# Two graph-and-expert layers in fp32 on one core: what a routed row carries, how rank one is written, and who prepares the second stage

## The chip, the cores and the metric

The kernel runs on one core of a Trainium2 chip, in one launch. The metric is the device time of a launch in microseconds (us), lower is better. The engines are named as the profile names them: PE is TensorE, PEld its weight loads, DVE VectorE, ACT ScalarE, POOL GpSimd, and SP SyncE, which here only issues DMAs. A difference of about 0.2% (some 4 us) is what a measurement of this kernel can tell from none.

## The reference

64 graphs of 256 nodes with 256 features make 16384 rows ("tokens"). Everything is fp32.

```python
x = x + relu(norm_adj @ (layernorm(x) @ W0 + b0))            # layer 0, graph
x = x + shared_mlp(layernorm(x)) + top2_of_4_experts(...)     # layer 0, experts
x = x + relu(norm_adj1 @ (layernorm(x) @ W1 + b1))            # layer 1, graph
t = layernorm(x)                                              # layer 1, experts
out = x + t                                                   # _moe starts from its tokens
for e in range(8):
    y = gelu(t @ w1[e] + b1[e]) @ w2[e] + b2[e]
    out = out + combine[:, e:e+1] * y                         # two of the eight weights per row are not 0
```

## The kernel before

**Two stages.** Stage A takes the graphs in 32 pairs (512 rows, four tiles of 128) through both graph layers, the first expert layer and the router of the second. Stage B is the second expert layer: 272 tiles of 128 routed rows, two to a unit, 136 units. The first 68 units serve each row's best expert ("rank one", `r == 0`), the other 68 its second best (`r == 1`).

**Stage A** is a software pipeline. `step(k)` holds code for pair `a = k` (graph layer 0), `b = k-1` (experts), `c = k-2` (graph layer 1), `d = k-3` (router), and on POOL `e = k-4` (the scatter `send`). 35 steps run, most inside a loop that is unrolled four times. Each engine has its own program, written in the order in which it shall run; they meet at semaphores. Every fp32 matrix is split in a high part (made by ACT) and a low part (the rest, made by DVE), and `mm3` multiplies them in three passes on PE. So a PE product often waits for a "low" line of DVE: `low` (line 675) makes `hl` and `s2l`, line 924 makes the gated `hl`. Between these, DVE runs `choices`, some 35 small operations on `ch_...` and `rt_...` tiles that pick the experts (lines 736 to 844).

On POOL a step does: the power for norm 2 (line 1096), the sum `xo = x + pay` for pair `d` (line 1129), eight indirect scatters of pair `e` (line 1115), the residual sum into `x` after layer 0's graph part (line 1106, two halves), then more powers and the second residual sum. SP writes `xo` to `out` (line 423) and after it loads the next `x`.

`pay` holds, for each row, 256 normalised values, two expert weights and the row number. `send` scatters `pay` to `routed0` and `routed1` at the places that `idx` gives, sorted by expert.

**The change of stage.** SP's `load_experts` fetches 4 MB of expert weights into `mstage` in four quarters. After its last step ACT copies them to the high parts `w1h` (line 624), and DVE subtracts to get the low parts `w1l` (line 1047). DVE first turns the counts into a table of tiles (`make_table(0)`). SP fills up the end of each expert's list with filler rows (line 432, eight for each rank), waits for all scatters, loads the biases `b1r` (cleared by POOL, line 1144) and then issues the units' loads `g <- routed` (line 447), once DVE has given the eight slots free (`slot_used`).

**Stage B.** For unit `u`, PE turns the hidden rows (`hidden_turned(u)`), runs `first_product(u+1)`, `rows_turned(u+2)` and `second_product(u)`. ACT runs `hidden_high(u)` (line 640), `gelu(u+1)`, `rows_high(u+2)` and `weighted(u)` (line 648), DVE `hidden_low(u)` (line 1059), `select(u)` and `rows_low(u+2)`. POOL then adds the weighted rows into `out` by two indirect DMAs with an addition (line 1151). Bank `6 + u % 2` may be written again when `y_ready` of two units before has come.

Of the kernel before, what the change touches and what calls it, by code (L numbers as in the profile page):

```python
# [16 lines left out]
P = 128  # L17
GRAPHS, N, D = 64, 256, 256
TOK = GRAPHS * N
T = 4  # L20
# [8 lines left out]
ROW = D + 4  # L29
# [63 lines left out]
def build(nc, a, out):  # L93
# [5 lines left out]
    with ctx:  # L99
# [22 lines left out]
        minus_half = keep("minus_half", [P, 16])  # L122
        mask_rows = keep("mask_rows", [P, P])
# [3 lines left out]
        cnt_f = keep("cnt_f", [P, 4 * R])  # L127

# [20 lines left out]
        xT3 = ka("xT3", [P, KD, PT])  # L149
        xo = ka("xo", [P, T, D])  # L150
        pay = [ka(f"pay_{s}", [P, T, ROW]) for s in range(2)]
# [8 lines left out]
        xnB = ka("xnB", [P, T, D])  # L160
        xThB, xTlB = ka("xThB", [P, KD, PT], f32r), ka("xTlB", [P, KD, PT], f32r)
# [18 lines left out]
        idx = [ka(f"idx_{s}", [P, 2, T], i32) for s in range(2)]  # L180
# [16 lines left out]
        wsel = [kc(f"wsel_{u}", [P, UT, 2]) for u in range(U)]  # L197
        isel = [kc(f"isel_{u}", [P, UT, 2], i32) for u in range(U)]
        S = ExitStack()
        keep("leaving", [P, 8 * E1 * P], fp32, S)  # L200
        mstage = keep("mstage", [P, E1 * WC], fp32, S)
        w1h = keep("w1h", [P, E1 * WC], f32r, S)
        B = ExitStack()
        scratch = [[keep(n, [P, NJ, E1], fp32, B) for n in ("ends_before_0", "jumps_0")]]
        B.close()
        w1l = keep("w1l", [P, E1 * WC], f32r, S)
        S.close()
# [7 lines left out]
        scratch.append([kc(n, [P, NJ, E1]) for n in ("ends_before_1", "jumps_1")])  # L215
# [18 lines left out]
        x1_ready, x3_ready, x3_summed = sem("x1_ready"), sem("x3_ready"), sem("x3_summed")  # L234
# [7 lines left out]
        x3_stored = sem("x3_stored")  # L242
# [10 lines left out]
        out_full, y_ready, sel_ready = sem("out_full"), sem("y_ready"), sem("sel_ready")  # L253

        dve_setup, act_steps, a_done, m_clear, b_steps, mb_steps = (sem(n) for n in ("dve_setup", "act_steps", "a_done", "m_clear", "b_steps", "mb_steps"))
# [104 lines left out]
        def _(sp):  # L360
# [48 lines left out]
            def step(k):  # L409
                d, nxt = ago(k, 3), ago(k, -1)  # L410
                if k[1] == 0 and k[2] == STEPS - 1:
                    load_experts()
                if starts(k):
                    if k[1] != 0 or k[2] >= 1:
                        sp.wait_ge(bank_full[BANK["ATg1"]], val(ago(k, 1), USES[BANK["ATg1"]], USE["ATg1"]))
                        hold(sp)
                        sp.wait_ge(deg_ready, val(ago(k, 1), 1, 1))
                        hold(sp)
                    load_adj(nxt)
                if active(d):  # L420
# [3 lines left out]
                if starts(k):  # L424
                    load(nxt)
# [4 lines left out]
            for r in range(2):  # L430
                for row in loaded(mybir.EngineType.SP, cnt_i, r * E1, E1, E1 * CAP):
                    sp.dma_start(routed[r][bass.ds(row, P), :], fillers).then_inc(padded, 16)  # L432
            for s in range(2):
                sp.wait_ge(scattered[s], (PAIRS // 2 + 1) * 2 * T * 16)
            sp.wait_ge(x3_stored, (PAIRS + 1) * 16)
            sp.sem_inc(a_done, 1)
            sp.wait_ge(m_clear, 1)
            sp.wait_ge(mb_kept, 2 * 16)
            for i, row in enumerate((0, LOW_ROW)):
                sp.dma_start(b1r[row:row + 1, :].bitcast(fp32), bias_parts[i].rearrange("(a e) n -> a (e n)", a=1)).then_inc(m_loaded, 16)  # L440
            sp.wait_ge(padded, 2 * R * 16)
# [6 lines left out]

            sp.wait_ge(table_ready, 1)
            over_units(sp, load_unit, lambda: sp.wait_ge(table_ready, 2))  # L450
# [4 lines left out]
        def _(act):  # L455
# [60 lines left out]

            def step(k):
                a, b, c, d, nxt = k, ago(k, 1), ago(k, 2), ago(k, 3), ago(k, -1)
                A, B, C_, D_ = active(a), active(b), active(c), active(d)
                if k[1] == 0 and k[2] == 0:  # L520
# [99 lines left out]
            quarter = E1 // 4  # L620
            for h in range(4):
                act.wait_ge(mw_loaded[h], 16 * 2 * quarter)
                cols = slice(h * quarter * WC, (h + 1) * quarter * WC)
                nc.scalar.activation(w1h[:, cols], mstage[:, cols], ACT.Copy).then_inc(mw_hi, 1)
            act.sem_inc(y_ready, V2)
# [11 lines left out]
            def hidden_high(t, u):  # L637
                n, v = unit_of(t, u), u % V2
# [3 lines left out]
            def weighted(t, u):  # L642
                n, v = unit_of(t, u), u % V2
                act.wait_ge(out_full, n + 1)
                act.wait_ge(sel_ready, n + 1)
                act.wait_ge(returned[u % U], slot_rows(t, u))
                for i in range(UT):
                    ins = nc.scalar.activation(ysb[u % U][:, i, :], ps[6 + v][:, i * D:(i + 1) * D], ACT.Copy, scale=wsel[u % U][:, i, 0:1])  # L648
                ins.then_inc(y_ready, 1)

            def unit(t, u, r):
                hidden_high(t, u)
# [4 lines left out]
                weighted(t, u)  # L657
# [3 lines left out]
            gelu(0, 0, 0)  # L661
            over_units(act, unit)

        @block.vector
        def _(dve):
# [49 lines left out]
            CHOICE_STEPS = 34  # L715

            def choices(b, d, B, D_):
# [102 lines left out]
                if D_:  # L820
# [6 lines left out]
                    after(V.tensor_copy(pay[s][:, :, D + 2:ROW], tok[:, :].unsqueeze(2).to_broadcast([P, T, 2])))  # L827
# [10 lines left out]
                    after(V.tensor_scalar(tok[:, :], tok[:, :], float(PT), None, ALU.add))  # L838
                    yield
# [5 lines left out]
                else:  # L845
                    V.sem_inc(choice_steps, 11)
                    k[0] += 11
# [12 lines left out]

            def step(k):
# [163 lines left out]
            def make_table(r):  # L1025
                ends_before, jumps = scratch[r]
# [16 lines left out]
            quarter = E1 * WC // 4  # L1043
            for h in range(4):
                dve.wait_ge(mw_hi, h + 1)
                cols = slice(h * quarter, (h + 1) * quarter)
                V.tensor_tensor(w1l[:, cols], mstage[:, cols], w1h[:, cols].bitcast(fp32), ALU.subtract).then_inc(mw_ready, 1)

            V.sem_inc(slot_used, U)

# [5 lines left out]
            def hidden_low(t, u):  # L1056
                n, v = unit_of(t, u), u % V2
# [3 lines left out]
            def select(t, u, r):  # L1061
# [3 lines left out]
                V.tensor_copy(isel[q][:, :, 0:1], g[q][:, :, D + 2:D + 3])  # L1065
                V.tensor_copy(wsel[q][:, :, 0:1], g[q][:, :, D + r:D + r + 1]).then_inc(sel_ready, 1)
                dve.wait_ge(sel_ready, n + 1)
                V.sem_inc(slot_used, 1)

            def unit(t, u, r):  # L1070
                hidden_low(t, u)
                select(t, u, r)
                if comes(t, u, 2):
                    rows_low(t, u, 2)

            rows_low(0, 0, 0)
            rows_low(0, 0, 1)
            make_table(1)
            over_units(dve, unit)

        @block.gpsimd
        def _(pool):
# [7 lines left out]
            G.sem_inc(x3_stored, 16)  # L1090
# [17 lines left out]
            def send(n):  # L1108
# [3 lines left out]
                s = slot(n, 2)  # L1112
                for t in range(T):
# [4 lines left out]
            def step(k):  # L1118
# [24 lines left out]
            pool.wait_ge(mask_ready, PAIRS)  # L1143
            G.memset(b1r[:, :].bitcast(fp32), 0.0).then_inc(m_clear, 1)
            send((None, 0, PAIRS - 1))

            def send_back(t, u, r):
                pool.wait_ge(y_ready, unit_of(t, u) + (V2 + 1))
                hold(pool)
                for i in range(UT):  # L1150
                    G.indirect_dma_start(out=out, out_offset=bass.IndirectOffsetOnAxis(ap=isel[u % U][:, i, 0:1], axis=0),  # L1151
                                         in_=ysb[u % U][:, i, :], in_offset=None, bounds_check=TOK - 1, oob_is_err=False,
                                         compute_op=ALU.add).then_inc(returned[u % U], 16)
# [326 lines left out]
```

## Time and profile before

| what | value |
|---|---|
| device time, median of 3 runs | 2151.92 us (2151.62 to 2152.46) |
| the profiled execution | 2147.54 us, of which the span is 2145.7 us |
| PE busy | 91% of the span |
| DVE, ACT, POOL busy | 63%, 58%, 52% |
| mean granted clock | 0.979 |
| stage A, change of stage, stage B | to about 1440 us, to about 1545 us, to the end |

The profiled execution lies 4.4 us (0.2%) below the median, and 1.84 us of it lie outside the span. A busy share is an average over the stages; the waits of PE show what a stage is worth.

### The profile page before, as it was taken

To read this page: it belongs to the slowest core of one execution; us is meant where nothing else is said; L and a number is where in the kernel's file an instruction comes from. 1 tells how busy PE (TensorE), PEld (TensorE's weight loads), DVE (VectorE), ACT (ScalarE), POOL (GpSimd) and SP (SyncE) were. 2 spreads that over 40 slices of the span, in tenths; PEclk is the share of its full clock that TensorE was granted. 3 is DMA by queue.
4 is the path that set the end of the run, shared out by engine and by line. 5 is a ranking of instruction groups with operands and counts; after the bars stand their busy time and mean duration, and the time that the engine had idled before them with its cause. 6 is when DMAs were issued, how large, how long until landed. Compare 5 with 4: busy or idle time off the path is not lost. (4 is left out here: it accounts for less than half of the span.)

```text
span 2145.7 us, 47227 instructions
## 1 busy us (share of the span) xinstructions
PE 1957.5 (91%) x14401; PEld 1818.0 (85%) x14402; DVE 1344.4 (63%) x4469; ACT 1245.4 (58%) x2742; POOL 1111.5 (52%) x959
## 2 busy tenths in 40 slices
PE   2899999999999999999999999996499999999997
PEld 2798888888888888888888888885499999999997
DVE  5677777777777777777777787765633333333332
ACT  3566666566665666556666566653355555555554
POOL 2134445544455444454445544545377767776776
PEclk9999999999999999999999999997699999999999
DMA  5111112111121111211113111114477777677774
GB/s 148 30 31 51 50 51 88 62 51 51 51 94 56 52 50 51 88 62 51 51 51 94 56 50 50 54 47 134 130 120 118 119 118 118 111 121 119 121 116 64
DMA packets 155382, 167.94 MB, mean 78 GB/s; under 512 B 19290, under 2 KB 146848, under 8 KB 155170
## 3 DMA queue, kind: packets, MB, share of 16 engines
q0 software_dynamic: 51776, 67.69, 17.3%
q1 hardware_dynamic: 101828, 96.57, 16.1%
q8 instruction: 105, 1.72, 0.3%
q10 hardware_dynamic: 1568, 1.09, 0.2%
q14 instruction: 105, 0.86, 0.1%
HBM read 76.58 MB, written 90.80 MB: 78 GB/s over the span
## 5 line engine op out<-in xcount | busy, mean ns | idle before, releaser
L1151 POOL DMA_INDIRECT out<-ysb,isel x272 | 421.9, 1551 | 199.4 <-ACT ysb L648 129.0
L1096 POOL TENSOR_TENSOR rs<-vp,minus_half 128x4 f32<-128x4 f32 (+1 forms) x128 | 170.7, 1334 | 665.9 <-DVE vp L697 567.1
L1115 POOL DMA_INDIRECT routed<-pay,idx x256 | 248.5, 971 | 77.1 <-issue 73.7
L1059 DVE TENSOR_TENSOR hTl<-bank,hTh 128x512 fp32r<-128x512 f32 x136 | 94.1, 692 | 246.7 <-ACT hTh L640 246.7
L648 ACT ACTIVATE ysb<-bank,wsel 128x256 f32<-128x256 f32 x272 | 114.4, 472 | 159.5 <-PE bank L1182 159.5
L675 DVE SCALAR_TENSOR_TENSOR hl<-bank,hh 128x512 fp32r<-128x512 f32 x192 | 128.1, 680 | 123.8 <-ACT hh L465 123.7
L1401 PE MATMUL bank<-b1r,ones_r 128*128 x544 | 180.1, 331 | 9.2 <-issue 7.1
L1054 DVE TENSOR_TENSOR gTl<-bank,gTh 128x512 fp32r<-128x512 f32 x136 | 94.1, 692 | 145.1 <-ACT gTh L630 145.1
L688 DVE BATCH_NORM_STATS2 st<-x 128x6 f32<-128x256 f32 x512 | 177.5, 408 | 2.7 <-DMA x<-in_x 2.0
L1181 PE MATMUL bank<-w1l,gTh 128*128 x544 | 154.9, 285 | 0.0
L1182 PE MATMUL bank<-w1h,gTl 128*128 x544 | 154.9, 285 | 0.0
L1180 PE MATMUL bank<-w1h,gTh 128*128 x544 | 154.6, 284 | 0.0
L1181 PE MATMUL bank<-w1l,hTh 128*128 x544 | 154.0, 283 | 0.0
L1180 PE MATMUL bank<-w1h,hTh 128*128 x544 | 153.8, 283 | 0.0
L1182 PE MATMUL bank<-w1h,hTl 128*128 x544 | 153.3, 282 | 0.0
L1182 PE MATMUL bank<-xThB,w0l 128*128 128x512 f32 x384 | 152.3, 397 | 0.0
L1181 PE MATMUL bank<-xTlB,w0h 128*128 128x512 f32 x384 | 152.0, 396 | 0.0
L1180 PE MATMUL bank<-xThB,w0h 128*128 128x512 f32 x384 | 151.4, 394 | 0.0
L465 ACT ACTIVATE hh<-bank 128x512 fp32r<-128x512 f32 x192 | 111.5, 595 | 62.1 <-PE bank L1182 62.0
L635 ACT ACTIVATE hf<-bank 128x512 f32<-128x512 f32 x136 | 81.3, 598 | 110.0 <-PE bank L1182 110.0
L1401 PEld LDWEIGHTS bank<-b1r,ones_r 128*128 128x128 f32 x544 | 103.8, 191 | 16.7 <-issue 16.6
L559 ACT ACTIVATE ch_pr<-ch_w 128x32 f32<-128x32 f32 x34 | 7.8, 230 | 183.6 <-DVE ch_w L793 183.6
(250 smaller groups left out, 7014.4 us busy)
## 6 DMA issues: line engine op xcount, KB each, us to landing
g<-routed SPq DMA_DIRECT2D x272, 130.0 KB, 2.6
out<-xo SPq DMA_DIRECT2D x32, 512.0 KB
adj<-in_adj SPq DMA_DIRECT2D x31, 512.0 KB, 6.7
x<-in_x SPq DMA_DIRECT2D x31, 512.0 KB, 5.4
out<-ysb,isel POOLq DMA_INDIRECT x272, 3.9
routed<-cst SPq DMA_DIRECT2D x32, 130.0 KB, 2.4
routed<-pay,idx POOLq DMA_INDIRECT x256, 3.9
mstage<-in_w SPq DMA_DIRECT2D x16, 256.0 KB, 5.5
```

What stands on the lines that cost most here:

```text
L465: nc.scalar.activation(dst, ps[BANK[job]][:, :], func).then_inc(hi_done[BANK[job]], 1)
L648: ins = nc.scalar.activation(ysb[u % U][:, i, :], ps[6 + v][:, i * D:(i + 1) * D], ACT.Copy, scale=wsel[u % U][:, i, 0:1])
L675: ins = V.scalar_tensor_tensor(out=dst, in0=bank[:, :], scalar=0.0, in1=hi, op0=op, op1=ALU.subtract)
L688: ins = V.bn_stats(st[q][:, t, :], src[:, t, :])
L1054: V.tensor_tensor(gTl[v][:, :], ps[v][:, :], gTh[v][:, :].bitcast(fp32), ALU.subtract).then_inc(gT_lo, 1)
L1096: G.tensor_tensor(rs[q][:, 0:cols], vp[q][:, 0:cols], minus_half[:, 0:cols], ALU.pow).then_inc(pow_ready[q], 1)
L1115: G.indirect_dma_start(out=routed[i], out_offset=bass.IndirectOffsetOnAxis(ap=idx[s][:, i, t:t + 1], axis=0), in_=pay[s][:, t, :], in_offs ...
L1151: G.indirect_dma_start(out=out, out_offset=bass.IndirectOffsetOnAxis(ap=isel[u % U][:, i, 0:1], axis=0), in_=ysb[u % U][:, i, :], in_offse ...
L1180: mm(o, left[0], right[0], start=start, stop=False)
L1181: mm(o, left[0], right[1], start=False, stop=False)
L1182: return mm(o, left[1], right[0], start=False, stop=stop)
L1401: mm(o, ones_r[:, 0:P], b1r[:, bass.ds(e * D + w * E1 * D, D)], start=True, stop=False)
```

## The change

Rows now carry two more numbers, the scale by which the layer norm divided, plus one, and the mean, so that `x + t` can be formed again in stage B as `t * (scale + 1) + mean`. `xo`, its sum on POOL and its 32 stores are gone. A unit of rank one computes `weight * y + mean` in its bank on ACT, adds `t * (scale + 1)` on DVE, and POOL writes the rows plainly; rank two still adds. The weights are split inside the last step of stage A, the biases' tile is cleared by DVE instead of POOL, rank two's fillers and the last pair's rank-two scatters come after those of rank one, and an activation of one column (`warm`) loads the Gelu table early. In a unit ACT and DVE make the next unit's hidden parts ahead of this unit's output.

```diff
-ROW = D + 4
+ROW = D + 5
@@ SP, step and after @@
-                if active(d):
-                    sp.wait_ge(x3_summed, val(d, 1, 1))
-                    hold(sp)
-                    sp.dma_start(out[rows_of(d, PT, PT), :].rearrange("(t p) f -> p t f", p=P), xo[:, :, :]).then_inc(x3_stored, 16)
                 if starts(k):
+                    if active(d):
+                        sp.wait_ge(xn_ready["3"], val(d, 1, 1))
                     load(nxt)
+            fill_up(0)
+            sp.wait_ge(scattered[0], (PAIRS // 2 + 1) * 2 * T * 16)
+            sp.wait_ge(scattered[1], PAIRS // 2 * 2 * T * 16)
+            sp.wait_ge(last_scattered[0], T * 16)
...
+            over_units(sp, load_unit, second_rank)
@@ ACT, step (only the last one) @@
+                if last:
+                    weights_high(0)
+                    weights_high(1)
                 if B or D_:
                     act.wait_ge(shift_ready, val(b, 1, 1))
                     nc.scalar.activation(ch["ex"][:, :, :], ch["key"][:, :, :], ACT.Exp).then_inc(exp_ready, 1)
+                if last:
+                    weights_high(2)
...
+                if last:
+                    weights_high(3)
+                    nc.scalar.activation(warm[:, :], minus_half[:, 0:1], ACT.Gelu)
@@ ACT, unit @@
+                    if r == 0:
+                        ins = nc.scalar.activation(half, half, ACT.Identity, scale=g[q][:, i, D:D + 1], bias=g[q][:, i, D + 4:D + 5])
...
-                hidden_high(t, u)
                 if comes(t, u, 1):
                     gelu(t, u, 1)
                 if comes(t, u, 2):
                     rows_high(t, u, 2)
-                weighted(t, u)
+                if comes(t, u, 1):
+                    hidden_high(t, u, 1)
+                weighted(t, u, r)
@@ DVE, choices @@
-                    after(V.tensor_copy(pay[s][:, :, D + 2:ROW], tok[:, :].unsqueeze(2).to_broadcast([P, T, 2])))
+                    after(V.tensor_copy(pay[s][:, :, D + 2:D + 3], tok[:, :].unsqueeze(2)))
+                    dve.wait_ge(rstd_ready["3"], val(d, 1, 1))
+                    after(V.tensor_tensor(pay[s][:, :, D + 3:D + 4], vp["3"][:, 0:T].unsqueeze(2), rs["3"][:, 0:T].unsqueeze(2), ALU.mult))
+                    after(V.tensor_copy(pay[s][:, :, D + 4:D + 5], mv["3"][:, :, 0:1]))
...
+                    after(V.tensor_scalar(pay[s][:, :, D + 3:D + 4], pay[s][:, :, D + 3:D + 4], 1.0, None, ALU.add))
@@ DVE, start of the last step @@
+                if k[1] == 0 and k[2] == STEPS - 1:
+                    V.memset(b1r[:, :].bitcast(fp32), 0.0).then_inc(b1_clear, 1)
+                    weights_low(0)
@@ DVE, after make_table(0) @@
+            for h in range(1, 4):
+                weights_low(h)
@@ DVE, unit @@
+                dve.wait_ge(y_scaled, n + 1)
+                if r == 0:
+                    for i in range(UT):
+                        ins = V.scalar_tensor_tensor(out=ysb[q][:, i, :], in0=g[q][:, i, 0:D], scalar=g[q][:, i, D + 3:D + 4],
+                                                     in1=ps[6 + u % V2][:, i * D:(i + 1) * D], op0=ALU.mult, op1=ALU.add)
@@ POOL, step and end @@
-                if D_:
-                    pool.wait_ge(xn_ready["3"], val(d, 1, 1))
-                    pool.wait_ge(x3_stored, val(d, 16, 16))
-                    G.tensor_tensor(xo[:, :, :], x[slot(d)][:, :, :], pay[slot(d, 2)][:, :, 0:D], ALU.add).then_inc(x3_summed, 1)
-            G.memset(b1r[:, :].bitcast(fp32), 0.0).then_inc(m_clear, 1)
```

Three places show what this does to the order on an engine. The first is POOL in a step of stage A's loop: the power for norm 2, then what stands ahead of the residual sum `x<-x,xnA`. Before:

```order
L1096 TENSOR_TENSOR rs<-vp,minus_half 128x4
L1098 TENSOR_TENSOR rs<-vp,rs 128x4
L1129 TENSOR_TENSOR xo<-x,pay 128x1024
L1115 DMA routed<-pay,idx 133120x260 x8
L1106 TENSOR_TENSOR x<-x,xnA 128x512 x2
L1096 TENSOR_TENSOR rs<-vp,minus_half 128x12
```

The same place now:

```order
L1135 TENSOR_TENSOR rs<-vp,minus_half 128x4
L1137 TENSOR_TENSOR rs<-vp,rs 128x4
L1160 DMA routed<-pay,idx 133120x261 x8
L1145 TENSOR_TENSOR x<-x,xnA 128x512 x2
L1135 TENSOR_TENSOR rs<-vp,minus_half 128x12
```

The scatters and the residual sum move up by one instruction; nothing else on POOL changes its place in the loop.

The second place is DVE where the last step begins: the statistics of the last pair (`st`, `mv`, `vp`), then `choices` for it, whose first row is the copy to `ch_lg`. Before:

```order
L688 BN_STATS st<-x 128x6 x4
L693 BN_AGGR mv<-st 128x2 x4
L696 TENSOR_SCALAR vp<-mv 128x4
L697 TENSOR_SCALAR vp<-mv 128x4
L746 COPY ch_lg<-bank 128x32
```

Now (the weights land in the tile `w1l` and are split in place):

```order
L706 BN_STATS st<-x 128x6 x4
L711 BN_AGGR mv<-st 128x2 x4
L714 TENSOR_SCALAR vp<-mv 128x4
L715 TENSOR_SCALAR vp<-mv 128x4
L893 MEMSET b1r 128x4096
L887 TENSOR_TENSOR w1l<-w1l,w1h 128x2048
L764 COPY ch_lg<-bank 128x32
```

The clearing of `b1r` and one quarter of the weights' low parts now stand ahead of the last choice; behind the table three quarters are left of four.

The third place is ACT in a unit of rank one. Before, where the bank's rows are weighted into `ysb`:

```order
L640 ACTIVATE hTh<-bank 128x512
L635 ACTIVATE hf<-bank 128x512
L629 REGISTER_ALU
L630 ACTIVATE gTh<-bank 128x512
L648 ACTIVATE ysb<-bank,wsel 128x256 x2
```

Now:

```order
L647 ACTIVATE hf<-bank 128x512
L641 REGISTER_ALU
L642 ACTIVATE gTh<-bank 128x512
L652 ACTIVATE hTh<-bank 128x512
L660 ACTIVATE bank<-bank,g 128x256 x2
```

The next unit's `hTh` moves from behind this unit's output to ahead of it, and the output stays in its bank.

## Rows read from the trace of the kernel before

**Rows 1.** By stretch: us; PE, PEld, DVE, ACT, POOL busy (instructions); granted clock; DMA.
```profile
1000.00:1300.00 300.00, 283.77 (x2011) 257.41 (x2010) 232.65 (x818) 190.00 (x435) 140.03 (x140) 1.00 0.18 57
1830.00:2100.00 270.00, 264.89 (x2217) 261.07 (x2216) 94.19 (x247) 149.03 (x309) 190.52 (x124) 1.00 0.70 118
```

**Rows 2.** Waits of PE over the whole span: us in total, times, longest.
```profile
PE bank L1180 <- DVE s2l L675: 33.6, 28, 1.7
PE bank L1360 <- DVE hl L924: 23.1, 32, 1.0
```

**Rows 3.** Timeline of DVE in one step of stage A: start, duration, idle before.
```profile
1265.30 0.22 DVE L766 SCALAR_TENSOR_TENSOR ch_r<-ch_oh,ch_key 128x64 f32<-128x64 f32 x1
...
1266.28 0.22 DVE L771 TENSOR_TENSOR ch_r<-ch_r,cs_m 128x64 f32<-128x64 f32 x1
...
1268.10 0.69 DVE L675 SCALAR_TENSOR_TENSOR hl<-bank,hh 128x512 fp32r<-128x512 f32 x1 [0.48 <-ACT hh L465]
1268.70 3.10 DVE L782 TENSOR_TENSOR ch_oh<-ch_r,cs_b 128x64 f32<-128x64 f32 x1
...
1271.84 1.35 DVE L688 BATCH_NORM_STATS2 st<-x 128x6 f32<-128x256 f32 x4
...
1274.33 0.68 DVE L675 SCALAR_TENSOR_TENSOR s2l<-bank,s2h 128x512 fp32r<-128x512 f32 x1
```

**Rows 4.** Timeline of POOL in the same step.
```profile
1256.70 2.39 POOL L1129 TENSOR_TENSOR xo<-x,pay 128x1024 f32<-128x1024 f32 x1
1259.27 1.03 POOL L1115 DMA_INDIRECT routed<-pay,idx  x1 [0.17 <-issue]
...
1268.19 0.96 POOL L1115 DMA_INDIRECT routed<-pay,idx  x1 [0.30 <-issue]
1269.17 2.54 POOL L1106 TENSOR_TENSOR x<-x,xnA 128x512 f32<-128x512 f32 x2
```

**Rows 5.** Timeline of DVE in the same step, two small operations of `choices`.
```profile
1281.05 0.18 DVE L826 TENSOR_REDUCE pay<-rt_q 128x4 f32<-128x32 f32 x1
1281.14 0.16 DVE L827 COPY pay<-tok 128x8 f32<-128x8 f32 x1
```

**Rows 6.** Timeline of DVE at the change of stage.
```profile
1497.34 0.19 DVE L746 COPY ch_lg<-bank 128x32 f32<-128x32 f32 x1 [10.84 <-PE bank L1302]
...
1502.43 3.67 DVE L802 TENSOR_SCALAR cs_a<-cs_s 128x8 f32<-128x8 f32 x1
...
1508.52 0.17 DVE L844 CAST idx<-idx_f 128x8 int32<-128x8 f32 x1
...
1518.45 8.89 DVE L1047 TENSOR_TENSOR w1l<-mstage,w1h 128x2048 fp32r<-128x2048 f32 x4
```

**Rows 7.** Timelines of POOL, SP and PE at the change of stage.
```profile
1502.54 3.52 POOL L1144 MEMSET b1r<- 128x4096 f32 x1
...
1511.92 11.93 SPq L432 DMA_DIRECT2D routed<-cst  x16
...
1527.18 56.43 SPq L447 DMA_DIRECT2D g<-routed  x36
...
1529.82 1.08 PE L1383 MATMUL bank<-cst,g 128*128 128x128 f32 x4 [28.10 <-DMA g<-routed]
```

**Rows 8.** Timeline of ACT at the change of stage.
```profile
1493.07 0.60 ACT L515 ACTIVATE xT<-bank 128x512 f32<-128x512 f32 x1 [1.21 <-PE bank L1192]
...
1501.79 7.29 ACT L624 ACTIVATE w1h<-mstage 128x2048 fp32r<-128x2048 f32 x4
```

**Rows 9.** The weights' loads into `mstage`: issue ns, first and last start, landing.
```profile
L407 SPq DMA_DIRECT2D mstage<-in_w x16: 379/469/755, 1482.9 to 1490.9; - x16
...
DMA to landing us min/median/max: 2.9/5.5/6.8
```

**Rows 10.** Timeline of one unit of stage B: DVE and PE.
```profile
1703.63 0.69 DVE L1059 TENSOR_TENSOR hTl<-bank,hTh 128x512 fp32r<-128x512 f32 x1 [1.67 <-ACT hTh L640]
...
1704.54 0.36 PE L1401 MATMUL bank<-b1r,ones_r 128*128 x1
```

More of the change, by code:

```diff
@@ L127, in build @@
         cnt_f = keep("cnt_f", [P, 4 * R])
+        pay = [keep(f"pay_{s}", [P, T, ROW]) for s in range(2)]
+        idx = [keep(f"idx_{s}", [P, 2, T], i32) for s in range(2)]
         stage_stack = ExitStack()
@@ L148, in build @@
         ThY, TlY = ka("ThY", [P, T, D], f32r), ka("TlY", [P, T, D], f32r)
-        xT3 = ka("xT3", [P, KD, PT])
-        xo = ka("xo", [P, T, D])
-        pay = [ka(f"pay_{s}", [P, T, ROW]) for s in range(2)]
+        xnB = ka("xnB", [P, T, D])
+        xThB, xTlB = ka("xThB", [P, KD, PT], f32r), ka("xTlB", [P, KD, PT], f32r)
+        xT3, mixed = ka("xT3", [P, KD, PT]), ka("mixed", [P, T, D])
         x = [ka(f"x_{s}", [P, T, D]) for s in range(RING)]
@@ L179, in build @@
         idx_f = ka("idx_f", [P, 2, T])
-        idx = [ka(f"idx_{s}", [P, 2, T], i32) for s in range(2)]
         A.close()
@@ L214, in build @@
         ysb = [kc(f"ysb_{u}", [P, UT, D]) for u in range(U)]
-        scratch.append([kc(n, [P, NJ, E1]) for n in ("ends_before_1", "jumps_1")])
+        w1l = kc("w1l", [P, E1 * WC], f32r)
+        mstage = w1l[:, :].bitcast(fp32)
+        w1h = kc("w1h", [P, E1 * WC], f32r)
+        scratch = [kc(n, [P, NJ, E1]) for n in ("ends_before", "jumps")]
         C.close()
@@ L241, in build @@
         scattered = [sem(f"scattered{s}") for s in range(2)]
-        x3_stored = sem("x3_stored")
+        last_scattered = [sem(f"last_scattered{r}") for r in range(2)]
         counts_ready, padded, table_ready = sem("counts_ready"), sem("padded"), sem("table_ready")
@@ L515, in router_in, with weights_high @@
                 nc.scalar.activation(xT3[:, i, :], ps[BANK[job]][:, :], ACT.Copy).then_inc(bank_free[BANK[job]], 1)
+            def weights_high(h):
+                quarter = E1 // 4
+                act.wait_ge(mw_loaded[h], 16 * 2 * quarter)
+                cols = slice(h * quarter * WC, (h + 1) * quarter * WC)
+                nc.scalar.activation(w1h[:, cols], mstage[:, cols], ACT.Copy).then_inc(mw_hi, 1)
             def step(k):
@@ L519, in step @@
                 A, B, C_, D_ = active(a), active(b), active(c), active(d)
+                last = k[1] == 0 and k[2] == STEPS - 1
                 if k[1] == 0 and k[2] == 0:
@@ L618, in _ @@
             over_steps(act, step)
[L620 to L625, printed above, removed]
             def rows_high(t, u, later):
@@ L635, in gelu, with hidden_high, weighted @@
                 nc.scalar.activation(hf[v][:, :], ps[2 + v][:, :], ACT.Gelu).then_inc(hf_ready, 1)
-            def hidden_high(t, u):
-                n, v = unit_of(t, u), u % V2
+            def hidden_high(t, u, later):
+                n, v = unit_of(t, u, later), (u + later) % V2
                 act.wait_ge(hidT_full, n + 1)
                 nc.scalar.activation(hTh[v][:, :], ps[4 + v][:, :], ACT.Copy).then_inc(hT_hi, 1)
-            def weighted(t, u):
-                n, v = unit_of(t, u), u % V2
+            def weighted(t, u, r):
+                n, v, q = unit_of(t, u), u % V2, u % U
                 act.wait_ge(out_full, n + 1)
-                act.wait_ge(sel_ready, n + 1)
-                act.wait_ge(returned[u % U], slot_rows(t, u))
                 for i in range(UT):
-                    ins = nc.scalar.activation(ysb[u % U][:, i, :], ps[6 + v][:, i * D:(i + 1) * D], ACT.Copy, scale=wsel[u % U][:, i, 0:1])
-                ins.then_inc(y_ready, 1)
+                    half = ps[6 + v][:, i * D:(i + 1) * D]
+                    if r == 0:
+                        ins = nc.scalar.activation(half, half, ACT.Identity, scale=g[q][:, i, D:D + 1], bias=g[q][:, i, D + 4:D + 5])
+                    else:
+                        if i == 0:
+                            act.wait_ge(returned[q], slot_rows(t, u))
+                        ins = nc.scalar.activation(ysb[q][:, i, :], half, ACT.Copy, scale=g[q][:, i, D + 1:D + 2])
+                ins.then_inc(y_scaled, 1)
             def unit(t, u, r):
-                hidden_high(t, u)
                 if comes(t, u, 1):
@@ L859, in lead_adj, with weights_low @@
                     low(f"ATg{q}", n, flat(ATl, q), flat(ATh, q).bitcast(fp32))
+            def weights_low(h):
+                quarter = E1 * WC // 4
+                dve.wait_ge(mw_hi, h + 1)
+                cols = slice(h * quarter, (h + 1) * quarter)
+                V.tensor_tensor(w1l[:, cols], mstage[:, cols], w1h[:, cols].bitcast(fp32), ALU.subtract).then_inc(mw_ready, 1)
             def step(k):
@@ L1041, in _ @@
             make_table(0)
[L1043 to L1047, printed above, removed]
+            for h in range(1, 4):
+                weights_low(h)
             V.sem_inc(slot_used, U)
+            V.sem_inc(y_ready, V2)
             def rows_low(t, u, later):
@@ L1112, in send @@
                 s = slot(n, 2)
+                if n[1] == 0 and n[2] == PAIRS - 1:
+                    for i in range(2):
+                        for t in range(T):
+                            G.indirect_dma_start(out=routed[i], out_offset=bass.IndirectOffsetOnAxis(ap=idx[s][:, i, t:t + 1], axis=0),
+                                                 in_=pay[s][:, t, :], in_offset=None).then_inc(last_scattered[i], 16)
+                    return
                 for t in range(T):
```

82 lines of the change are left out of this document (42 added, 40 removed).

## The prediction

> **What bounds the kernel now.** I read the table by stretch first. In stage A (1000 to 1300 us) PE is busy for 283.77 of 300 us, in stage B (1830 to 2100 us) for 264.89 of 270 us [rows 1]. So PE sets the time, and a change is worth what it takes out of PE's idle time: some 5% of a stage A of about 1440 us, and 2% of stage B. The reader should see in the same rows that DVE's 232.65 us and POOL's 190.52 us are no bounds.
>
> Next come PE's waits. Two matter, both in stage A and both once in nearly every step: for the low part `s2l`, 33.6 us in 28 waits (1.2 us each), and for the gated `hl` of line 924, 23.1 us in 32 waits (0.72 each) [rows 2]. The question is what makes DVE late there.
>
> The timeline of one step answers for `s2l`. Line 782, a product of two SBUF tiles of 128x64, takes 3.10 us, while line 771, of the same form, takes 0.22 [rows 3]. POOL's row tells why: its residual sum (line 1106) starts at 1269.17 and takes 2.54 us, to 1271.71, and line 782 ends at 1268.70 + 3.10 = 1271.80 [rows 3, 4]. It ends with POOL's sum, and only then do the statistics (line 688, four rows from 1271.84) and `s2l` follow. So about 2.9 us of DVE's step are a block by POOL. Line 782 began 0.47 us before the sum's recorded start, so POOL takes hold at least that early, though not as early as its last scatter's start at 1268.19 [rows 4], when DVE still worked at its usual pace.
>
> [...]
>
> **Stage A, step by step.** The sum `xo` goes: 2.39 us on POOL from 1256.70, the first scatter following at 1259.27 [rows 4]. Without it that scatter starts 0.17 us behind 1256.70, 2.4 us earlier; the eight scatters and the residual sum all move up so, since they wait for nothing but issue. The sum is then recorded at 1266.8 to 1269.3, and holds DVE from 1266.3 or somewhat earlier.
>
> This does not take the block away, it moves it. At 1266.28 DVE stands at line 771, again with two SBUF tiles [rows 3]; it is then held until about 1269.4 in place of line 782. Behind it came 1268.10 - 0.48 - 1266.28 = 1.34 us of work up to the place where DVE waited 0.48 us for ACT's `hh`, of which line 771 itself is about 0.25; then line 675 (0.60 to the next start) and line 782 at its own price of about 0.25 [rows 3]. So the statistics start at 1269.4 + 1.1 + 0.6 + 0.25 = 1271.35 and not at 1271.84. That is 0.5 us gained per step in the wait for `s2l`, not the 2.4 us that POOL gained: DVE's own 0.48 us of waiting is all that the shift uses up.
>
> [...]
>
> The added work: three small operations in `choices` (scale, mean, plus one). Two small ones stand 1281.14 - 1281.05 = 0.09 us apart, and a single one is recorded with 0.16 [rows 5]. So three cost 0.25 us, at most 0.48. They stand behind `s2l` and ahead of the gated `hl`, so they add to that wait in full. SP's 32 stores of `xo` and the next `x`, which no longer waits for them, are off PE's path.
>
> Net per step: 0.5 - 0.25 = 0.25 us; in 28 steps 7 us. Bounds: 0 (a gain of 0.48 eaten by 0.48) and 0.48 x 28 = 13 us (the added operations hide).
>
> **The change of stage.** PE waits 28.10 us for the first unit's rows, to 1529.82 [rows 7]. The chain to it on DVE: line 746 at 1497.34, the last `idx` at 1508.52, the table, then four quarters of `w1l` from 1518.45, 8.89 us; after them `slot_used` lets SP load `g` at 1527.18 [rows 6, 7].
> - Line 802 takes 3.67 us from 1502.43, under POOL's MEMSET of `b1r` (1502.54, 3.52 us) [rows 6, 7]. The MEMSET leaves POOL, so this line falls to its own 0.2: -3.5 us.
> - DVE's MEMSET stands in 10.84 us of idle time ahead of line 746 [rows 6]. I take 3.5 us for it, POOL's price, and nothing for the end; if it should hold up POOL's next power, the choice starts 3.5 us later.
> - The first `w1l` quarter also stands there, but it waits for ACT. ACT's last `xT` copy runs from 1493.07 to 1493.67, then the first `w1h` quarter takes 7.29/4 = 1.82 [rows 8], and DVE's subtraction 8.89/4 = 2.22 [rows 6]: 1497.7 in place of 1497.34, +0.4 us. The loads are issued from 1482.9 to 1490.9 and land within 6.8 us, the first quarter of them long before [rows 9]. On ACT the other quarters follow while it would wait for DVE.
> - The three added operations: +0.25. One quarter fewer behind the table: -2.2.
> - SP's 16 fillers took 11.93 us from 1511.92 [rows 7]; eight take 6, and neither is last there.
>
> Sum: -3.5 + 0.4 + 0.25 - 2.2 = -5 us, bounds -2 and -8. The early Gelu table moves what lay beside PE's work before: 0. Rank two's eight fillers (6 us) fall inside the lead that eight slots of `g` give, 8 x 4.35: 0.
>
> **Stage B.** A unit lasts 270/62 = 4.35 us (POOL's 124 scatters are two per unit); ACT is busy for 149.03/62 = 2.4, DVE for 1.5, POOL for 3.07, PE for 4.27 of it [rows 1]. In rank one DVE gains two passes over 128x256 out of a bank, priced as line 675's 0.69 for 512 columns [rows 3]: 0.7, so 2.2 of 4.35. ACT keeps its five operations. PE took `hTl` 0.2 us after it was done (1703.63 + 0.69 against 1704.54, DVE having waited 1.67 for ACT) [rows 10]; with `hTh` ahead of the output it comes earlier, so PE has more room. The bank is written again only two units later, 8.7 us, and the added passes delay its release by about 1 us. POOL may start a unit's scatter 1 us later, which only the very end shows. I take 0, bounds -3 and +3.
>
> **Sum.** -7 - 5 + 0 = -12: the profiled execution, 2147.54 us, becomes 2135.5. It lies 4.4 below the median of the runs, 2151.92, so the median becomes **2140 us**.
>
> **Rivals.**
> - *Stage A gains nothing* (0.14): the block by POOL lasts as long past line 771 as it did, or the three operations cost their 0.48. For it: 0.25 us per step is a small difference of two terms. Then only -5: 2147.
> - *Slower: POOL's hold reaches one line further up* (0.07). If it begins 1.0 us or more before 1266.3, line 766 at 1265.30 is caught, and all of line 766 to 771 comes behind the sum. The statistics come 1.0 - 0.5 us later than now, +0.25 for the operations: 0.7 x 28 = 20, less 5: 2167. Against it: at 1268.19 DVE was still free, 0.98 before the sum.
> - *Slower: the unit's new order makes PE wait* (0.06): a wait of 0.3 us in each of rank one's 68 units gives +20, less 12: 2160. It decides once the bank's or `hTl`'s margin is below nothing. Against it: PE's idle time there is 0.08 us per unit, and the margins grow.
> - *DVE gets through* (0.07): no two-tile line meets the sum, and the 2.9 us block vanishes. Both waits of PE go, 33.6 + 23.1 = 57, and 5 more: 2090. Against it: line 771 at 1266.28 stands right in the new window.
>
> **How the numbers follow.** The forecast with its bounds has 0.62: -7, -5 and 0 with 0 to -13, -2 to -8 and -3 to +3 give 2128 to 2153. With the first rival the range is 2126 to 2153; both slower rivals and the freed DVE lie outside, 0.20; 0.04 is left for what I have not thought of. About 0.2%, 4.3 us, is what a measurement can tell here. Faster by more: 0.60 of the forecast, half of the first rival and the freed DVE, 0.74. Within it: 0.02, 0.07 and half of the rest, 0.11. Slower: 0.07, 0.06 and 0.02, 0.15.
>
> **What the profile after would show.** Right: POOL's first scatter 0.2 us behind the power, the long DVE line no longer 782 but 771's counterpart, at about 3 us; PE's wait for `s2l` at about 0.7 us and that for `hl` at about 1; a one-quarter subtraction ahead of the last choice; no long line 802; the first `g` some 5 us sooner after the last step; PE in stage B as busy as now. Wrong: a 3 us line at 766's place, or none; PE's wait for `y_ready` or `hTl` in rank one; DVE's MEMSET with POOL's power waiting beside it.

## The result, and the profile after

The changed kernel takes 2098.86 us (2095.54 to 2100.3, four runs) against 2151.77 us for the one before: ratio 0.9759, 95% interval 0.9747 to 0.9771. That is 53 us, where 12 were forecast and the range ended at 2126. The profiled execution of after has a span of 2093.7 us, 52.0 less than before.

I split both spans at three marks that both traces have: the first and the last execution of line 782 (now 800), a two-tile line, which means that both its inputs are SBUF tiles, the first transposes of stage B, and the end.

| stretch | before, us | after, us | difference | forecast |
|---|---|---|---|---|
| start to the first line 782 | 76.5 | 78.9 | +2.4 | 0 |
| first to last line 782 (stage A) | 1424.0 | 1384.9 | -39.1 | -7 |
| last line 782 to PE's first rows of stage B | 29.3 | 23.1 | -6.2 | -5 |
| stage B | 615.9 | 606.8 | -9.1 | 0 |

The table by stretch of the changed kernel, its columns as in [rows 1], shows PE busier in both stages (291.17 of 300 us; 278.38 of 280):

```profile
1000.00:1300.00 300.00, 291.17 (x2069) 265.80 (x2068) 230.32 (x853) 195.40 (x447) 132.24 (x139) 1.00 0.16 51
1500.00:1780.00 280.00, 278.38 (x2338) 274.41 (x2336) 150.87 (x324) 166.11 (x324) 126.01 (x128) 1.00 0.41 124
```

PE's waits over the span, after. Of the two of [rows 2] the one for `s2l` has gone from 33.6 to 4.6 us, the one for the gated `hl` has stayed:

```profile
PE bank L1403 <- DVE hl L955: 22.4, 32, 0.9
PE bank L1223 <- DVE s2l L693: 4.6, 4, 1.6
```

The timeline of DVE in a step of after, and then that of POOL (line 789 was 771, 791 was 773, 800 was 782, 1145 was 1106; before in [rows 3, 4]):

```profile
1276.17 0.23 DVE L789 TENSOR_TENSOR ch_r<-ch_r,cs_m 128x64 f32<-128x64 f32 x1
1276.44 0.23 DVE L791 TENSOR_TENSOR ch_r<-ch_r,cst 128x64 f32<-128x64 f32 x1
...
1278.60 1.18 DVE L800 TENSOR_TENSOR ch_oh<-ch_r,cs_b 128x64 f32<-128x64 f32 x1
...
1279.81 1.35 DVE L706 BATCH_NORM_STATS2 st<-x 128x6 f32<-128x256 f32 x4
```

```profile
1266.45 0.20 POOL L1137 TENSOR_TENSOR rs<-vp,rs 128x4 f32<-128x4 f32 x1
1267.21 1.03 POOL L1160 DMA_INDIRECT routed<-pay,idx  x1 [0.56 <-issue]
...
1276.15 0.96 POOL L1160 DMA_INDIRECT routed<-pay,idx  x1 [0.30 <-issue]
1277.13 2.56 POOL L1145 TENSOR_TENSOR x<-x,xnA 128x512 f32<-128x512 f32 x2
```

Neither line 789 nor 791 is held. Only line 800 is, until the sum ends at 1279.69, and for 1.18 us where it was 3.10. An ordinary step is 42.27 us long and was 44.10. Yet the next rows, of another step of after (DVE's, then POOL's), show how near that is:

```profile
1232.61 3.30 DVE L791 TENSOR_TENSOR ch_r<-ch_r,cst 128x64 f32<-128x64 f32 x1
```

```profile
1233.28 2.54 POOL L1145 TENSOR_TENSOR x<-x,xnA 128x512 f32<-128x512 f32 x2
```

There line 791 began 0.67 us ahead of POOL's sum and was held; in the step above it began 0.69 us ahead and was free.

The change of stage, DVE, after (before in [rows 6]), and PE's first rows:

```profile
1450.25 3.47 DVE L893 MEMSET b1r<- 128x4096 f32 x1 [0.79 <-issue]
1458.45 2.29 DVE L887 TENSOR_TENSOR w1l<-w1l,w1h 128x2048 fp32r<-128x2048 f32 x1 [4.73 <-ACT w1h L524]
...
1465.75 0.17 DVE L820 TENSOR_SCALAR cs_a<-cs_s 128x8 f32<-128x8 f32 x1
...
1478.48 6.69 DVE L887 TENSOR_TENSOR w1l<-w1l,w1h 128x2048 fp32r<-128x2048 f32 x3
```

```profile
1486.89 1.09 PE L1426 MATMUL bank<-cst,g 128*128 128x128 f32 x4 [22.00 <-DMA g<-routed]
```

Line 820 (802 before) is back from 3.67 to 0.17 us, and a quarter of `w1l` stands ahead of the last choice.

In stage B the low hidden part `hTl` is made once in each unit; its third and its 67th execution, before and then after, give the length of a unit: (1830.68 - 1549.46)/64 = 4.394 us, and (1782.98 - 1506.55)/64 = 4.319.

```profile
1549.46 0.69 DVE L1059 TENSOR_TENSOR hTl<-bank,hTh 128x512 fp32r<-128x512 f32 x1 [1.69 <-ACT hTh L640]
1830.68 0.69 DVE L1059 TENSOR_TENSOR hTl<-bank,hTh 128x512 fp32r<-128x512 f32 x1 [1.73 <-ACT hTh L640]
```

```profile
1506.55 0.69 DVE L1088 TENSOR_TENSOR hTl<-bank,hTh 128x512 fp32r<-128x512 f32 x1 [1.36 <-ACT hTh L652]
1782.98 0.69 DVE L1088 TENSOR_TENSOR hTl<-bank,hTh 128x512 fp32r<-128x512 f32 x1 [1.36 <-ACT hTh L652]
```

Rank two gains as much (4.384 to 4.319), though it still scatters with an addition.

### The profile page after: what moved, and what is told of

Read it like the earlier page. It is cut to its first block and busy times, and to the rows that moved or that the text cites. A ratio compares the mean times of both kernels' runs of the same rounds, so it can differ in the third digit from the quotient of the medians.

```text
span 2093.7 us, 47169 instructions
## 1 busy us (share of the span) xinstructions
PE 1947.6 (93%) x14401; PEld 1818.4 (87%) x14402; DVE 1365.5 (65%) x4566; ACT 1255.5 (60%) x2743; POOL 958.1 (46%) x926
## 5 line engine op out<-in xcount | busy, mean ns | idle before, releaser
L1160 POOL DMA_INDIRECT routed<-pay,idx x248 | 242.4, 977 | 88.3 <-issue 88.3
L1195 POOL DMA_INDIRECT out<-ysb,isel x136 | 211.0, 1551 | 81.7 <-DVEq L1105 44.6
L1192 POOL DMA_INDIRECT out<-ysb,isel x136 | 133.9, 984 | 183.4 <-DVE ysb L1098 158.4
L652 ACT ACTIVATE hTh<-bank 128x512 fp32r<-128x512 f32 x136 | 81.3, 597 | 211.6 <-PE bank L1426 209.7
L1145 POOL TENSOR_TENSOR x<-x,xnA 128x512 f32<-128x512 f32 x64 | 81.5, 1299 | 64.3 <-ACT xnA L488 63.7
```

What stands on the lines that cost most here:

```text
L1160: G.indirect_dma_start(out=routed[i], out_offset=bass.IndirectOffsetOnAxis(ap=idx[s][:, i, t:t + 1], axis=0), in_=pay[s][:, t, :], in_offs ...
L1192: G.indirect_dma_start(out=out, out_offset=at, in_=ysb[q][:, i, :], in_offset=None, bounds_check=TOK - 1, oob_is_err=False).then_inc(retur ...
L1195: G.indirect_dma_start(out=out, out_offset=at, in_=ysb[q][:, i, :], in_offset=None, bounds_check=TOK - 1, oob_is_err=False, compute_op=ALU ...
```

## The experiments

Each time is a median, each ratio against the kernel before in the same session, with its interval.

**1. Before without `xo`.** POOL's sum and SP's 32 stores are left out, so that the output lacks `x + t`; SP's next load waits for the norm of `x` instead of the store.

```diff
-                    G.tensor_tensor(xo[:, :, :], x[slot(d)][:, :, :], pay[slot(d, 2)][:, :, 0:D], ALU.add).then_inc(x3_summed, 1)
```

> The kernel before with only the sum xo on POOL and its 32 stores left out (the output lacks x + t); the other parts of the change are not in it. Theory (POOL's residual sum, 2 us earlier, falls where DVE has no line with two SBUF tiles): line 782 falls from 3.1 to about 1.2 us, a step of stage A from 44.1 to about 42.1 us, PE's wait for s2l from 33.6 to under 6 us, the whole 38 to 44 us shorter, about 2110 us. Rival (stage A gained for another reason, such as its order around the last step): under 10 us shorter. Stage B keeps 4.39 us per unit in either case.

2106.1 us, 0.9781 (0.9755 to 0.9807). Line 782 falls to 1.17 us, the step to 42.25, the wait for `s2l` is not among PE's seven largest any more; a unit of stage B stays at 4.39. This one part makes all of stage A's gain: 1384.4 us between the first and the last line 782, 1384.9 in the changed kernel.

**2. After with a sum of that size back**, in two halves, stored nowhere; SP's next load waits for it.

```diff
+                        G.tensor_tensor(xo[:, :, :], x[slot(d)][:, 2 * i:2 * i + 2, :], pay[slot(d, 2)][:, 2 * i:2 * i + 2, 0:D], ALU.add).then_inc(xo_done, 1)
```

> The changed kernel with a sum of xo's size back at its old place on POOL, in two halves into a scratch tile that nothing stores. Theory (place of the residual sum on POOL): DVE's line 800 is blocked for about 3 us again, the step is 44 us or more (44.3 if the three added operations now show), and the time is 36 to 48 us above the changed kernel, 2135 to 2147 us. Rival (the 32 stores of 512 KB, which are still gone, were what cost time): within 5 us of the changed kernel.

2141.59 us, 0.9956 (0.9942 to 0.9970): 43 us lost again. PE's waits of this run:

```profile
PE bank L1232 <- DVE s2l L696: 33.8, 27, 1.6
```

So it was neither the stores nor the DMA traffic, but where the sum puts POOL's next one.

**3. After with the old order in a unit.**

```diff
+                weighted(t, u, r)
                 if comes(t, u, 1):
                     hidden_high(t, u, 1)
-                weighted(t, u, r)
```

and on DVE likewise `finish` ahead of `hidden_low`.

> The changed kernel with the old order in a unit of stage B: ACT makes the next hidden high part behind this unit's output, DVE the next hidden low part behind this unit's finish. Theory (the order gave stage B's 9 us): a unit lasts 4.39 us again in both ranks, the time is 9 to 20 us above the changed kernel, more in rank one, where the two added passes then delay the hidden low part by 0.7 us. Rival (the order is worth nothing, and stage B gained by something else): within 3 us of the changed kernel, 4.32 us per unit.

2148.32 us, 0.9990 (0.9974 to 1.0005). The loss of 49 us is far above what I expected: 5.04 us per unit in rank one, 4.38 in rank two. PE's waits, and DVE in one unit:

```profile
PE bank L1444 <- DVE hTl L1088: 27.9, 65, 1.8
```

```profile
1604.04 0.87 DVE L1098 SCALAR_TENSOR_TENSOR ysb<-g,bank 128x256 f32<-128x256 f32 x2 [1.91 <-ACT bank L660]
1605.08 0.69 DVE L1088 TENSOR_TENSOR hTl<-bank,hTh 128x512 fp32r<-128x512 f32 x1 [0.18 <-DVE ysb L1098]
```

With the output ahead of it, `hTl` comes behind ACT's output and DVE's two passes, and PE waits for it in 61 of rank one's 68 units, 0.43 us on average. That is over half of the 0.72 us that a unit grew; the rest shows as longer busy time of PE and stays open. The new order is what makes the added passes free.

**4. After with line 800 behind the statistics and `s2l`** (one step of `choices` is taken later).

```diff
-                    go()
+                    if i == 0:
+                        go()
...
                     low("S2", b, s2l[:, :], s2h[:, :].bitcast(fp32), ALU.max)
+                go()
                 go()
```

> The changed kernel with DVE's line 800, the next line with two SBUF tiles, put behind the statistics and s2l, when POOL's residual sum is over. Theory (the rest of the block, 1.18 us, still delays DVE's chain to the gated hl): no line of DVE is over 0.3 us there, PE's wait for hl falls from 22 us to under 8, the time is 12 to 24 us below the changed kernel, 2075 to 2087 us. Rival (the wait for hl is set by ACT's chain and not by DVE): hl's wait stays at about 22 us, the time within 4 us of the changed kernel.

2097.64 us, 0.9745 (0.9719 to 0.9771): no gain. Line 800 is free (0.21 us), but the wait for `hl` is 21.8 us. The rival was right; the rows of ACT, DVE and PE in one step show why:

```profile
1295.32 0.69 ACT L481 ACTIVATE ef<-bank,eb 128x512 f32<-128x512 f32 x1 [0.55 <-PE bank L1227]
...
1296.39 1.20 ACT L598 ACTIVATE hh<-bank 128x512 fp32r<-128x512 f32 x2 [0.38 <-DVE bank L953]
```

```profile
1295.66 1.29 DVE L953 TENSOR_TENSOR bank<-bank,ef 128x512 f32<-128x512 f32 x2
1297.02 1.29 DVE L957 TENSOR_TENSOR hl<-bank,hh 128x512 fp32r<-128x512 f32 x2
```

```profile
1297.77 0.39 PE L1405 MATMUL bank<-o_bias,cbT 128*128 128x256 f32 x1 [0.66 <-DVE hl L957]
```

PE's product goes to ACT (`ef`), DVE, ACT (`hh`), DVE (`hl`) and back to PE. Each waits for the one before; DVE's queue is not what is late.

**5. Before, whole, with line 782 moved in the same way.**

> The kernel before, whole, with one thing else: DVE's line 782 stands behind the statistics and s2l and no longer ahead of them; POOL and its sum xo are as they were. Theory (the block by POOL's residual sum is the cost, and xo is only what placed it): no 3 us row of line 782, PE's wait for s2l falls from 33.6 to under 8 us, the step from 44.1 to about 42.3 us, the time 30 to 42 us below the kernel before, 2110 to 2122 us. Rival (POOL must be free of the sum xo for the step to be shorter): within 6 us of the kernel before.

2104.67 us, 0.9771 (0.9744 to 0.9799). `xo` and its stores are all there, and the step is 42.33 us. In 25 steps POOL's sum now holds another line, but later and for less (DVE, then POOL):

```profile
1236.01 1.10 DVE L696 TENSOR_SCALAR vp<-mv 128x4 f32<-128x4 f32 x1
...
1238.11 0.21 DVE L782 TENSOR_TENSOR ch_oh<-ch_r,cs_b 128x64 f32<-128x64 f32 x1
```

```profile
1234.53 2.55 POOL L1108 TENSOR_TENSOR x<-x,xnA 128x512 f32<-128x512 f32 x2
```

One step of `choices` taken later on DVE gives what the removal of `xo` gave.

**6. After with three copies of 128x4 on DVE ahead of line 789**, 0.25 us of work.

```diff
+                for i in range(3):
+                    V.tensor_copy(spare[:, 4 * i:4 * i + 4], tok[:, :])
```

> The changed kernel with three more copies of 128x4 on DVE just ahead of line 789, some 0.25 us of work a step. Theory (POOL's residual sum holds DVE's two-tile lines from 0.68 us ahead of its recorded start, and line 791 now starts 0.69 us ahead of it): line 791 starts about 0.43 us ahead and is held for about 3 us in nearly every step, the step is 43.6 us or more, the time 30 to 50 us above the changed kernel, 2129 to 2149 us. Rival (the copies cost what they last): at most 8 us above the changed kernel.

2132.75 us, 0.9915 (0.9886 to 0.9945): 34 us for 0.25 us of work a step, since the counterpart of line 791 is now held in 21 steps:

```profile
1176.33 3.12 DVE L794 TENSOR_TENSOR ch_r<-ch_r,cst 128x64 f32<-128x64 f32 x1
```

```profile
1176.81 2.55 POOL L1148 TENSOR_TENSOR x<-x,xnA 128x512 f32<-128x512 f32 x2
```

The step is 43.87 us. The gain of the change hangs on a few hundredths of a microsecond.

**7. After with line 800 late and a clearing of 128x256 on POOL (0.33 us) ahead of its sum.**

> The changed kernel with line 800 behind the statistics, as in the run that moved it alone, and a clearing of 128x256 on POOL between the scatters and the residual sum, some 0.3 us. Theory (the few steps of 44 to 45 us there are those in which line 791 or 789 was held, by 0.01 to 0.1 us of margin): no two-tile line of DVE is held any more, five long steps of some 1.6 us net go, 2086 to 2094 us. Rival (the clearing itself takes hold earlier, or the long steps have another cause): 2095 us or more.

2096.25 us, 0.9733 (0.9702 to 0.9765): a miss. Three long steps of 48 us remain. In two of them line 789's counterpart is held for 2.85 us, 0.2 us ahead of the sum, in the third line 791's. What comes first in each of the three is on PE, 18 to 19 us ahead of the held line: PE stood idle for 1.8 to 2.0 us, and 0.5 to 1.3 us after it went on its granted clock fell from 2.4 to 1.2 GHz for 3.4 us (the 0.5 near the end of each row, columns as in [rows 1]):

```profile
356.60:360.00 3.40, 3.40 (x19) 3.40 (x17) 1.44 (x3) 2.04 (x4) 0.00 (x0) 0.51 0.71 183
530.70:534.10 3.40, 3.40 (x19) 3.40 (x17) 1.41 (x3) 2.01 (x4) 0.00 (x0) 0.50 0.85 255
1046.10:1049.50 3.40, 3.40 (x18) 3.40 (x18) 0.08 (x1) 0.94 (x3) 0.00 (x0) 0.51 0.59 168
```

PE's products come late then, and DVE's lines behind them; that this is what brought the lines into the sum is argued from this order, as no run takes the falls away. But every step of 47 us or more, in any of the kernels, has such a fall in it, so the rival (another cause) was right in part.

**8. After without the three added operations** (the rows carry 1.0 as scale and mean).

> The changed kernel without the three added operations in choices (the rows then carry 1.0 as scale and mean, set once). Theory (the wait for the gated hl is the way of PE's own product through ACT and DVE and back, and DVE has room ahead of it): within 4 us of the changed kernel, and the wait for hl stays at 22 us. Rival (they stand ahead of hl and land in its wait, as forecast): 7 us below the changed kernel, about 2092 us, and the wait for hl 7 us shorter.

2098.22 us, 0.9745 (0.9720 to 0.9770), the wait for `hl` 22.1 us: the three cost nothing.

**9. Before with the new order in a unit**, rows, copies and scatter as they were.

> The kernel before with only the new order in a unit of stage B: ACT makes the next hidden high part ahead of this unit's output, DVE the next hidden low part ahead of its copies; rows, scatter and output are those of before. Theory (the order alone makes a unit of either rank shorter by 0.07 us): 4.32 us per unit in both ranks against 4.39, 136 x 0.07 = 9 us below the kernel before, about 2143 us. Rival (what gave it is the row or the copy that went): 4.39 us per unit, within 3 us of the kernel before.

2168.6 us, 1.0086 (1.0069 to 1.0103), the wrong way: 4.52 us per unit in both ranks. ACT's waits over the span tell why:

```profile
ACT ysb L648 <- DVE wsel L1068: 134.7, 135, 1.4
```

ACT's output now waits for the copy `wsel`, 1 us in every unit, since on DVE that stands behind the next `hTl`; all that ACT does next comes late, `gTl` too, and every second or third unit takes 4.7 us. The change has no `wsel`: ACT reads the weight from the row.

**10. After with `b1r` cleared by POOL.**

> The changed kernel with b1r cleared by POOL after its last step again, and not by DVE. Theory (the clearing on POOL holds DVE's line 820 of the last choice): line 820 takes 3.6 us and not 0.2, PE's first rows of stage B come 3.5 us later behind the last choice, the time is 3 to 4 us above the changed kernel, 2102 us. Rival (the wait for SP's fillers and loads is the later one): PE's first rows come at the same distance, no difference.

2104.71 us, 0.9796 (0.9773 to 0.9818). The interval is too wide for a few us; the profile shows it: line 820 takes 2.30 us, not 3.6, and PE's first rows come 28.6 us behind the last choice's start (1489.30 - 1460.73) and not 26.2.

```profile
1465.81 2.30 DVE L820 TENSOR_SCALAR cs_a<-cs_s 128x8 f32<-128x8 f32 x1
```

**11. Before with line 782 late and the new order.**

> The kernel before with line 782 behind the statistics and with the new order in a unit, nothing else: rows, xo, its stores and the adding scatter are those of before. Theory (the change's gain is where two instructions stand, and not what rows carry): 47 and 9 us below the kernel before, 2096 us, within 6 us of the changed kernel in spite of the change of stage as it was. Rival (the two gains overlap, or need the lighter traffic): 2105 us or more.

2123.34 us, 0.9874 (0.9856 to 0.9891). It gains 48 us in stage A (1375.9 us) and loses 19 in stage B (634.6); a unit is 4.51 us, as in run 9.

**12. The same with `select`'s two copies ahead of the next `hTl`.**

```diff
+                select(t, u, r)
                 if comes(t, u, 1):
                     hidden_low(t, u, 1)
-                select(t, u, r)
```

> The kernel before with line 782 behind the statistics and the new order in a unit, as in the run that had both, and in a unit DVE's two small copies of select now ahead of the next hidden low part. Theory (ACT's output there waited 0.95 us for the copy wsel, which stood behind that low part, and through gTl this held PE in every second unit; the change has no such copy): 4.32 us per unit in both ranks, ACT's output no longer waits for wsel, about 2096 us. Rival (the new order by itself makes units longer, and stage B gained by the lighter traffic): 4.5 us per unit again, about 2122 us.

2094.23 us, 0.9742 (0.9726 to 0.9759); 4.33 and 4.32 us per unit. With the rows, the sum `xo`, its stores and the adding scatter of before, and with the old change of stage, it is as fast as the changed kernel. Stage A is even 14 us shorter there (1370.7 us between the first and the last line 782). No step of the loop has line 771 or 773 held, but that is not the whole reason: neither has one in runs 5 and 11, whose code for stage A is the same, and theirs took 1381.8 and 1375.9. In the profiled execution of run 5 the granted clock fell to 1.2 GHz in the loop three times, in run 11 once (3.4 us each), in run 12 not at all. So a part of the 14 us belongs to the execution and not to the code.

**13. After with line 800 late and a power of 128x12 (2.3 us) on POOL where `xo` stood.**

```diff
+                    G.tensor_tensor(spare[:, 16:28], spare[:, 0:12], minus_half[:, 0:12], ALU.pow)
```

> The changed kernel with line 800 behind the statistics and a power of 128x12 on POOL (2.3 us) where the sum xo stood, ahead of the scatters; nothing reads what it writes. Theory (POOL's residual sum must come later than DVE's lines 789 and 791 in every step, also in those whose PE was late, and earlier than no two-tile line behind the statistics): the long steps of 44.8 and 47.5 us go, line 789 or 791 is never held, stage A is 10 to 14 us shorter than in the changed kernel, 2084 to 2090 us. Rival (the long steps are PE's own): 2095 us or more.

2093.03 us, 0.9730 (0.9712 to 0.9748), 6 us below the changed kernel and between the two expectations. In the loop no line 789 or 791 is held, not even in the two steps with a fall of the granted clock (from 354.4 and 699.2 us), which are 45.6 and 45.4 us long; stage A is 7 us shorter and not 10 to 14.

**14. After with rows of 264 numbers (1056 bytes).** `ROW = D + 8`.

> The changed kernel with rows of 264 numbers (1056 bytes) and not 261 (1044); the three more carry nothing. Theory (the rows' width makes the 16 first filler stores land later, behind which the load of bias_parts stands): ACT's first norm starts at about 27.5 us and not at 30.5, the time is 3 us below the changed kernel. Rival (the start is late for another reason): it starts at 30.5 to 31.3 us as in the kernels of 261, no difference beyond 2 us.

2091.47 us, 0.9728 (0.9709 to 0.9748). ACT's first norm, here and then in the changed kernel:

```profile
26.82 2.07 ACT L495 ACTIVATE xnA<-x,rs 128x256 f32<-128x256 f32 x4 [5.93 <-DMA bias_parts<-mb_lo]
```

```profile
30.51 2.07 ACT L495 ACTIVATE xnA<-x,rs 128x256 f32<-128x256 f32 x4 [10.11 <-DMA bias_parts<-mb_lo]
```

The 3.7 us at the start are the rows' width. At the change of stage PE now waits last for `w1l` (20.4 us) and no longer for `g`; from the last line 800 to PE's first rows it is 21.5 us, 1.6 less.

**15. Both of these.**

> The changed kernel with both of the last two edits: line 800 behind the statistics and the power of 128x12 on POOL where the sum xo stood, and rows of 264 numbers. Theory (the two gains lie in different places, stage A's loop and the landing of DMAs at the start and at the change of stage): 6 and 7 us add up, 2084 to 2088 us, below both kernels. Rival (one hides the other): 2090 us or more.

2085.38 us, 0.9702 (0.9689 to 0.9716): the two gains add up, and this is the fastest version, 13 us below the changed kernel.

## Why the prediction was wrong, step by step

- *PE sets the time; `s2l` is late because POOL's residual sum holds a two-tile line of DVE.* Right: runs 1, 2 and 5 take the block away, or put it back, each in another way.
- *"The sum is then recorded at 1266.8 to 1269.3, and holds DVE from 1266.3 or somewhat earlier. ... This does not take the block away, it moves it."* This step failed. POOL gained less than forecast: behind `xo`, 2.39 us long, the first scatter followed after 0.17 us [rows 4], behind the 0.20 us operation that is now ahead of it after 0.56, where the forecast kept the 0.17. Counted from where `xo` stood or would stand (1256.70; 1266.45 + 0.15 = 1266.60), the sum came 12.47 us later before and comes 10.53 later now, a shift of 1.94 and not 2.4. So in before's time it is recorded at 1267.23. It holds DVE from 0.68 us ahead of that, 1266.55. Lines 771 (1266.28 in [rows 3]) and 773 (0.25 behind it) have then begun. Until line 782 DVE has nothing that is held, and of the 3.1 us only 1.2 remain. By the forecast's shift of 2.4 the hold would begin at 1266.09 and line 771 be caught; the 0.46 us in between let both lines through. Run 6 shows the other side of it: with line 791's counterpart held in most steps, a step is 43.87 us, 0.23 shorter than before, near the 0.25 forecast. What was wrong is whether a line meets the sum, not what a meeting costs. The rival "DVE gets through" (2090, chance 0.07) came nearest, but half of it missed too: line 800 still meets the sum for 1.2 us, and PE's wait for `hl` has stayed. Its argument against was that line 771 stands right in the new window; that line had begun 0.27 us ahead of it.
- *0.5 us of gain a step.* The step gained 1.83. In an ordinary step PE's idle time fell from 2.09 us to 0.66: the wait for `s2l` (1.22) and that for `cb` (0.21) are gone, the one for `hl` (0.66) is what is left. The other 0.4 shows as shorter busy time of PE, 42.01 against 41.60 us for the same 297 products; why is open.
- *The three operations land in the wait for `hl`, 0.25 us a step.* Wrong: run 8 gives 0. Run 4 says why: that wait is a round trip of PE's own product.
- *The change of stage, -5.* Right in sum: from line 746's start to PE's first rows 32.48 us before, 26.23 now, -6.2. Line 802 gave 3.5, the quarter of `w1l` 2.2, as forecast. The +0.4 for the quarter ahead of the last choice is not in these numbers but ahead of them: line 746 started 3.67 us behind ACT's last `xT`, its counterpart 4.04.
- *Stage B, 0 with bounds of 3.* Mis-sized: -9.1. The rival took the new order for a risk; run 3 shows the reverse, as without it rank one would lose 0.7 us a unit. Runs 3, 9 and 12 show what belongs together: `hTh` ahead of the output gains 0.07 us a unit only if ACT's output waits for nothing on DVE. The 0.07 sit mostly in every fourth unit, some 4.7 us long before and 4.55 now, 4.2 the others; why the order shortens these was not settled.
- *What was missing:* rows of 1044 bytes, +3.7 us at the start (run 14).
- *The range.* Its lower end, 2126, has no term behind it: the bounds add up to 2128, and the first rival lies at 2147.

## What to carry to other kernels

When an operation on POOL goes or comes, do not count its time: find the microsecond at which POOL's next long read of SBUF begins, and which lines of DVE stand there. A line moved on DVE can be worth most of a whole rewriting (run 5: 48 us, where the change gained 53), and a gain that rests on such a meeting can be lost by 0.25 us of work (run 6). Forecast a meeting of this kind with both outcomes at like chances unless the margin is larger than the error of the shift.

## What the runs showed of the hardware

- POOL's hold on DVE begins about 0.68 us ahead of the sum's recorded start. Over 13 of the kernels (before, after and runs 1 to 12 without 7), where the sum follows a scatter, all 109 two-tile lines that began 0.4 to 0.665 us ahead of it were held, 11 of 44 at 0.666 to 0.687, and none of 124 at 0.688 to 0.90.
- Lines with one SBUF tile are held too: the TENSOR_SCALAR of run 5 took 1.10 us, and 0.17 elsewhere. The Trainium skill, "SBUF — State Buffer", section "Who interferes with whom", names `copy`, `cast` and `tensor_scalar` as such, in their faster modes; the row agrees, though it does not show in which mode the line ran. POOL's MEMSET, which reads nothing, holds one as well (2.30 us in run 10).
- Behind 16 stores of rows of 1044 bytes a load lands later than behind rows of 1040 or 1056: ACT's first norm waits for `bias_parts`, which SP issues behind them, and starts at 30.5 to 31.3 us in the nine kernels with such rows, and at 26.8 to 28.2 in the eight others. Why is open.
